# Attention with scores made twice, keys on partitions for the exponentials, and fp32 projections

### What does this kernel compute?

```python
x = x + tanh(g_xattn) * attention(layernorm(x), ctx, ctx, mask)      # softmax(q k^T / sqrt(32) + mask) v, then w_o
x = x + tanh(g_ffn) * ffn(layernorm(x))

def fp4_quant_dequant(x):      # blocks of 16 along the last axis
    scale = maximum(max(abs(xb)) / 6.0, 1e-12)
    return GRID[searchsorted(MID, abs(xb / scale))] * sign(xb) * scale
def fp4_linear(x, w): return fp4_quant_dequant(x) @ fp4_quant_dequant(w).T
def ffn(x): return fp4_linear(silu(fp4_linear(x, w_gate)) * fp4_linear(x, w_up), w_down)      # 512 -> 1408 -> 512
```

### Which lines change?

Scores are made twice. The first set, rows on partitions, serves the maxima alone. TensorE turns these and adds them, negated, to a second set that has keys on partitions; ScalarE takes the exponential of 512 columns at a time into the layout that the product with the values reads, so nothing is turned. The sums over keys come from products with a matrix of zeros and ones, VectorE inverts them, and TensorE spreads them over a head's 32 rows. Both projections are one fp32 product each, without halves. The second layer normalisation is on ScalarE (mean, subtraction, sum of squares), and its reciprocal deviation is applied after the gate and up products. The loads come in a new order, and every engine's list of stages is new.

```diff
 SP_ORDER = """
-load*3 turn load*2 turn*3 load*3 turn*3 load*2 turn load turn load turn load turn*2 load*2 turn*2 load*2 turn*6
+x gates x mask ctx wk wq load*4 wv load*2 turn load turn wo load turn load turn*3 load*2 turn load*2 turn*2 load*2 turn load
+turn*2 load*2 turn*3 load turn load turn*4
 """
...
                 def query(m):
-                    pe.wait_ge(wq_split, m + 1)
-                    pe.wait_ge(xt_split, NT)
+                    if m == 0:
+                        pe.wait_ge(wq_loaded, 16)
+                        pe.wait_ge(x_copied, NT)
                     part = slice(m * P, (m + 1) * P)
                     for c in range(DC):
-                        for w, a, first in ((wq_hi, xt_hi, True), (wq_hi, xt_lo, False), (wq_lo, xt_hi, False)):
-                            last = nc.tensor.matmul(ps[:, m, 0:ROWS], w[:, c, part], a[:, c, :], start=(c == 0 and first),
-                                                    stop=(c == DC - 1 and w is wq_lo))
+                        last = nc.tensor.matmul(ps[:, m, 0:ROWS], wq[:, c, part], xt[:, c, :], start=(c == 0), stop=(c == DC - 1))
                     last.then_inc(q_done, 1)
...
+                def turn_maxima(t):
+                    pe.wait_ge(max_ready, 4 * t + 4)
+                    turn_tile(0, neg_max[:, t % 2], 1).then_inc(max_turned, 1)
+
+                def exponents(t):
+
+                    if t == 0:
+                        pe.wait_ge(heads_ready, 8)
+                    pe.wait_ge(max_copied, t + 1)
+                    tile = slice(t * P, (t + 1) * P)
+                    for r in range(4):
+                        nc.tensor.matmul(ps[:, r, :], bias[:, t, :], ident_b[:].unsqueeze(1).broadcast_to([P, 4, P]),
+                                         start=True, stop=False, skip_group_check=True)
+                    for c in range(DC):
+                        for r in range(4):
+                            s = slice(r * HD, (r + 1) * HD)
+                            nc.tensor.matmul(ps[:, r, c * P:(c + 1) * P], k_t[s, c, :], q[s, c, tile], start=False, stop=False,
+                                             skip_group_check=True)
+                    for c in range(DC):
+                        for r in range(4):
+                            s = slice(r * HD, (r + 1) * HD)
+                            last = nc.tensor.matmul(ps[:, r, c * P:(c + 1) * P], head_rows[s, c:c + 1].broadcast_to([HD, KEYS]),
+                                                    neg_t[s, t % 2], start=False, stop=(c == DC - 1), skip_group_check=True)
+                            if c == DC - 1:
+                                last.then_inc(exponents_ready, 1)
+
+                def sum_p(t):
+
+                    pe.wait_ge(exp_done, 4 * t + 4)
+                    if t >= 1:
+                        pe.wait_ge(x1_done, t)
+                    else:
+                        pe.wait_ge(v_copied, 1)
+                    for c in range(4):
+                        for r in range(4):
+                            last = nc.tensor.matmul(ps[r * HD:(r + 1) * HD, X_BANK, 0:P], head_cols[:, c], pt[t % 2][:, r, c * P:(c + 1) * P],
+                                                    start=(c == 0), stop=(c == DC - 1), skip_group_check=True)
+                    last.then_inc(p_summed, 1)
                 def weigh_v(t):
-                    pe.wait_ge(p_copied, 4 * t + 4)
+                    pe.wait_ge(exp_done, 4 * t + 4)
                     if t == 0:
                         pe.wait_ge(k_copied, 1)
                         pe.wait_ge(v_copied, 1)
                     else:
-                        pe.wait_ge(o_ready, t)
+                        pe.wait_ge(o_copied, t)
                     for c in range(4):
                         for r in range(4):
                             h = 4 * c + r
                             last = nc.tensor.matmul(ps[r * HD:(r + 1) * HD, O_BANK, c * P:(c + 1) * P], v[:, h * HD:(h + 1) * HD],
-                                                    pt[:, r, c * P:(c + 1) * P], start=True, stop=True, skip_group_check=True)
+                                                    pt[t % 2][:, r, c * P:(c + 1) * P], start=True, stop=True, skip_group_check=True)
                     last.then_inc(p_used, 1)
-                def turn_inverses(t):
-
-                    pe.wait_ge(inv_spread, t + 1)
-
-                    if t >= 1:
-                        pe.wait_ge(x1_done, t)
-                    else:
-                        pe.wait_ge(v_copied, 1)
-                    turn_tile(X_BANK, inv_den, DC).then_inc(inv_turned, 1)
+                def spread_inverses(t):
+
+                    pe.wait_ge(inv_ready, t + 1)
+                    for c in range(DC):
+                        last = nc.tensor.matmul(ps[:, X_BANK, c * P:(c + 1) * P], head_spread[:, c], inv_den[:], start=(c == 0), stop=(c == DC - 1),
+                                                skip_group_check=True)
+                    last.then_inc(inv_spread, 1)
                 def project_out(j):
                     t, half = divmod(j, 2)
                     if j == 0:
-                        pe.wait_ge(wo_split, DC)
+                        pe.wait_ge(wo_loaded, 16)
                     if half == 0:
-                        pe.wait_ge(ot_split, t + 1)
+                        pe.wait_ge(o_ready, t + 1)
                     for c in range(half * DC // 2, (half + 1) * DC // 2):
-                        for a, w, first in ((ot_hi, wo_hi, True), (ot_hi, wo_lo, False), (ot_lo, wo_hi, False)):
-                            last = nc.tensor.matmul(ps[:, X_BANK, :], a[:, c, :], w[:, c, :], start=(c == 0 and first),
-                                                    stop=(c == DC - 1 and a is ot_lo))
+                        last = nc.tensor.matmul(ps[:, X_BANK, :], ot[t % 2][:, c, :], wo[:, c, :], start=(c == 0), stop=(c == DC - 1))
...
+                def maxima_copy(t):
+                    act.wait_ge(max_turned, t + 1)
+                    if t >= 2:
+                        act.wait_ge(exponents_ready, 4 * t - 4)
+                    nc.scalar.activation(neg_t[:, t % 2], ps[:, 0, 0:P], ACT.Copy).then_inc(max_copied, 1)
+
                 def exps(n):
                     t, r = divmod(n, 4)
-                    act.wait_ge(max_ready, n + 1)
-                    if t >= 1:
-                        act.wait_ge(p_turned, n - 3)
+                    act.wait_ge(exponents_ready, n + 1)
                     if t >= 2 and r == 0:
-                        act.wait_ge(inv_ready, t - 1)
-                    for c in range(4):
-                        hd = 4 * c + r
-                        last = nc.scalar.activation(prob[:, r, c * KEYS:(c + 1) * KEYS], ps[:, r, c * KEYS:(c + 1) * KEYS], ACT.Exp,
-                                                    bias=neg_max[:, t % 2, hd:hd + 1], scale=1.0, accum_out=den[:, t % 2, hd:hd + 1])
-                    last.then_inc(exp_done, 1)
-
-                def p_copy(n):
-                    act.wait_ge(p_turned, n + 1)
-                    if n >= 4:
-                        act.wait_ge(p_used, n // 4)
-                    nc.scalar.activation(pt[:, n % 4], ps[:, n % 4, :], ACT.Copy).then_inc(p_copied, 1)
-
-                def spread_inverses(t):
-                    act.wait_ge(inv_ready, t + 1)
-                    if t >= 1:
-                        act.wait_ge(inv_turned, t)
-                    nc.scalar.activation(inv_den[:].rearrange("p (h d) -> p h d", d=HD),
-                                         inv_head[:, t % 2].unsqueeze(2).broadcast_to([P, HEADS, HD]), ACT.Copy).then_inc(inv_spread, 1)
-
-                def inverses_copy(t):
-                    act.wait_ge(inv_turned, t + 1)
+                        act.wait_ge(p_used, t - 1)
+                        act.wait_ge(p_summed, t - 1)
+                    nc.scalar.activation(pt[t % 2][:, r], ps[:, r, :], ACT.Exp).then_inc(exp_done, 1)
+
+                def o_copy(t):
+                    act.wait_ge(p_used, t + 1)
                     if t >= 1:
                         act.wait_ge(o_ready, t)
-                    nc.scalar.activation(den_t, in_chunks(X_BANK), ACT.Copy, scale=O_SCALE).then_inc(inv_copied, 1)
+                    nc.scalar.activation(o_raw, in_chunks(O_BANK), ACT.Copy).then_inc(o_copied, 1)
+
+                def ffn_x(t):
+                    act.wait_ge(x1_done, t + 1)
+                    if t >= 2:
+                        act.wait_ge(xqu["divided"], t - 1)
+                    nc.scalar.activation(xn[:, t % 2], x1[:, t, :], ACT.Copy, scale=1.0 / D, accum_out=f_mean[:, t:t + 1]).then_inc(f_mean_ready, 1)
+                    act.wait_ge(f_mean_ready, t + 1)
+                    nc.scalar.activation(xn[:, t % 2], x1[:, t, :], ACT.Identity, bias=f_mean[:, t:t + 1], scale=-1.0).then_inc(f_xn_ready, 1)
+
+                def ffn_square(t):
+                    act.wait_ge(f_xn_ready, t + 1)
+                    if t >= 1:
```

(129 more changed lines are left out.)

154 lines of the change are left out of this document (55 added, 99 removed).

### Where does the old version spend its time?

The page is one execution under the profiler, slowest core; times in us unless marked ns, Lnnn a source line. Parts: engine busy times, 40 slices in busy tenths (PEclk is TensorE's granted clock), DMA queues, the critical chain, the costliest instruction groups (busy, mean ns, idle before and its releaser), DMA issues.

```text
span 207.2 us, 3195 instructions; the slowest of 8 cores (203.8 to 207.2 us)
## 1 busy us (share of the span) xinstructions
PE 161.9 (78%) x984; PEld 86.9 (42%) x984; DVE 170.2 (82%) x314; ACT 112.4 (54%) x299; POOL 149.1 (72%) x119
## 2 busy tenths in 40 slices
PE   0035999865769596397937997999998999999893
PEld 0033944431636254244412443454544456554451
DVE  0679984885897969969799599998999999999772
ACT  2008153999798989977525244626344645362310
POOL 1024092998868696994878959989978999987410
PEclk9999999996799979769995799999999999999999
DMA  5799977067550804770082612663916227033022
GB/s 121 222 348 347 255 228 204 2 129 180 100 101 4 189 14 103 161 143 3 0 153 63 140 51 58 164 130 90 193 33 127 74 53 141 12 76 76 2 100 108
DMA packets 52609, 24.33 MB, mean 117 GB/s; under 512 B 35312, under 2 KB 50672, under 8 KB 52080
## 3 DMA queue, kind: packets, MB, share of 16 engines
q1 hardware_dynamic: 52592, 24.12, 48.1%
HBM read 14.42 MB, written 1.05 MB: 75 GB/s over the span
## 4 chain that ended last, share of the span: by engine, by line
PE 36%; ACT 16%; DVE 16%; issue 11%; POOL 10%; DMA 6%; SPq 4%; ACTq 0%; DVEq 0%; POOLq 0%
PE ps L610 11%; PE ps L636 9%; DMA early<-proj_dram 6%; PE ps L580 6%; ACT probabilities L714 5%; PE ps L500 5%; ACT ps L299 3%; DVE w_level L306 3%; PE ps L511 3%; DVE ps L273 3%; POOL w_halves L465 2%; PE ps L362 2%; ACT w_halves L703 2%; DVE w_level L313 2%; POOL projections L451 2%
## 5 line engine op out<-in xcount | busy, mean ns | idle before, releaser
L610 PE MATMUL ps<-wgu,fx_hi 128*128 128x512 f16 (+1 forms) x192 | 55.7, 373 | 3.0 <-DVE fx_lo L862 2.5
L461 POOL TENSOR_TENSOR w_level<-w_level,w_scale 128x1024 f32<-128x1024 f32 (+2 forms) x20 | 34.1, 1711 | 13.9 <-DVE w_level L313 13.8
L362 PE MATMUL ps<-ident,probabilities 128*128 128x128 f32 x124 | 21.5, 307 | 24.9 <-DVE probabilities L786 15.0
L465 POOL TENSOR_TENSOR w_halves<-w_level,w_halves 128x1024 f16<-128x1024 f32 (+2 forms) x20 | 36.0, 1805 | 4.4 <-ACT w_halves L703 4.2
L289 POOL TENSOR_TENSOR w_value<-w_raw,w_inverse 128x1024 f32<-128x1024 f32 (+2 forms) x20 | 34.0, 1700 | 5.0 <-DVE w_inverse L282 4.2
L610 PE MATMUL ps<-wgu,fx_lo 128*128 128x512 f16 (+1 forms) x96 | 35.7, 372 | 0.0
L299 ACT ACTIVATE ps<-w_value 128x512 f32<-128x512 f32 (+1 forms) x34 | 20.5, 602 | 23.0 <-DVE w_level L313 13.4
L636 PE MATMUL ps<-wd,projections 128*128 128x512 f16 x132 | 30.3, 379 | 1.9 <-DVE x L904 1.9
L306 DVE SCALAR_TENSOR_TENSOR w_level<-ps,w_value 128x512 f32<-128x512 f32 (+1 forms) x34 | 22.3, 655 | 8.7 <-ACT ps L299 7.0
L362 PEld LDWEIGHTS ps<-ident,probabilities 128*128 128x128 f32 x124 | 16.1, 156 | 31.3 <-issue 13.4
L610 PEld LDWEIGHTS ps<-wgu,fx_hi 128*128 128x128 f16 x192 | 18.8, 100 | 22.7 <-issue 3.2
(11 more groups left out here) (88 smaller groups left out, 267.0 us busy)
## 6 DMA issues: line engine op xcount, KB each, us to landing
w_raw<-w_all_dram SPq DMA_DIRECT2D x30, 256.0 KB, 4.0
projections<-proj_dram SPq DMA_DIRECT2D x2, 1024.0 KB, 12.3
early<-proj_dram SPq DMA_DIRECT2D x2, 1024.0 KB, 12.8
x<-x_dram SPq DMA_DIRECT2D x2, 512.0 KB, 6.3
out_dram<-xn SPq DMA_DIRECT2D x4, 256.0 KB, 2.2
w_raw<-w_all_dram SPq DMA_DIRECT2D x4, 192.0 KB, 2.5
context<-mask_dram SPq DMA_DIRECT2D x1, 256.0 KB, 8.2
context<-ctx_t_dram SPq DMA_DIRECT2D x1, 256.0 KB, 10.9
```

What stands on the lines that cost most here:

```text
L362: last = nc.tensor.transpose(ps[:, bank, c * P:(c + 1) * P], src[:, c * P:(c + 1) * P], ident[:])
L461: nc.gpsimd.tensor_tensor(level, level, per_block(w_scale[:, k % DEPTH], n), ALU.mult).then_inc(wqu["scaled"], 1)
L465: nc.gpsimd.tensor_tensor(w_half(k, 1), w_final(k), w_half(k, 0), ALU.subtract).then_inc(w_split, 1)
L610: last = nc.tensor.matmul(ps[:, 2 * (i % 2) + side, 0:n * P], a[:, t, c, :], wgu[:, side, u0:u0 + n, c, part], start=(c == 0 and first), s ...
```

### What were the times without the change?

| | |
|---|---|
| median of 3 runs | 210.57 us (209.08 to 210.92) |
| profiled execution | 209.06 us, span of its slowest core 207.2 us |
| busy: TensorE, VectorE, ScalarE, GpSimd | 161.9, 170.2, 112.4, 149.1 us |
| ScalarE, copies of turned probabilities (L722) | 9.8 us, 16 of 662 ns |
| ScalarE, accumulator reads (L714) | 15.1 us, 64 of 236 ns |
| ScalarE: L728, L735, L674, L654, L658, L662 | 2.8, 2.3, 2.6, 2.3, 2.4, 2.6 us |
| VectorE: L792, L804, L847, L855 | 2.5, 2.6, 2.8, 2.4 us |
| TensorE: bias L532, weighted values L557 | 6.0, 4.3 us |
| DMA issues | projections 1024 KB each, a weight chunk of 2 units 512 KB |

### What was expected?

The prediction took no engine alone as the limit from 42 to 60 us, ScalarE closest, and TensorE later. It summed 210.6 - 2 (queries) + 2 (tiles) - 8 (idling) = 202.6 us, predicting 202.5 us, 194 to 210 us.

### What happened to the run time?

The kernel now needs 6.6% less time.

The kernel with the change takes 196.0 us (195.64 and 196.36), against 209.8 us for the kernel before (median of four, 208.62 to 210.92): 13.8 us less, a ratio of 0.934, with a 95% interval of 0.923 to 0.945. The kernel before was also run beside each experiment; its medians there were 209.2 and 210.2 us, so differences of about 1 us between runs of different rounds say nothing. (The kernel quantises 20 chunks of weights, not 18 as said further up.)

The account below looks back on a forecast made before the run.

Parts of the forecast that it names:

- ScalarE comes closest to a limit from 42 to 60 us: Attention, 42 to 60 us: no engine alone at its limit; ScalarE busy 16.76 of 18 us, TensorE 10.48, alternating with GpSimd.
- About 41 us come off ScalarE: ScalarE: exponentials save 27 us, copies, inverses and fp16 halves 25 us; second normalisation and new copies give back 11.
- Queries end 2 us sooner: Before attention: key weights some 6 us sooner, fp32 queries 4 us more on the path; net 2 us sooner.
- Over four tiles TensorE has 2 us more to do: Attention tiles: 5.5 us of transposes go per tile; second bias, scores, maxima and sums come; 2 us more over four tiles.
- Of 21.5 us in which TensorE idles between 42 and 120 us, 8 come back: TensorE, 42 to 120 us: 8 of 21.5 us idle recovered, as VectorE and GpSimd stay busy with weights.
- The gain is how much sooner the gate and up products begin in earnest: Feed-forward part: TensorE is the limit from 110.62 us, so the gain is how much sooner that point comes.
- The granted clock has no term in the sum: TensorE, 42 to 60 us: clock averaging 0.81 was noted, but the sum gave it no time.
- The other side, weights that arrive late: Attention tiles: longer serial chain and later weight chunks, nothing recovered, 214 us; chance of slower 0.09.

### Why was the prediction right on the direction and short on the size?

The change gained 13.8 us (209.8 to 196.0 us), where 8 us had been forecast. The main cause: the new attention layout took the exponentials' cost off ScalarE, and ScalarE's free time was used to relieve VectorE, which is 96% busy from 42 to 110 us. With the second normalisation back on VectorE, and all else as after, the kernel took 203.5 instead of 196.0 us, for 7.7 us of VectorE's time (2.3 of them spent held up beside GpSimd). The same move in the kernel before, where ScalarE was busy for 93% of the time from 42 to 60 us, made it slower (216.2 against 210.2 us, one execution). Then 4.3 us hang on the new order of loads (200.35 us with the old one). With both put back the kernel took 208.2 us, only 1% under the kernel before: the layout and the fp32 projections buy little by themselves, and the layout's worth is the room on ScalarE that the normalisation moved into. The fp32 projections alone, in the kernel before, won nothing (207.3 and 208.4 us on two cores that took 205.5 and 204.7 us before).

Point by point:

- **ScalarE comes closest to a limit from 42 to 60 us, and TensorE alternates with it.** Right. ScalarE was busy for 16.76 of 18 us; adding the normalisation's 9.0 us to it in that kernel cost some 6 us, though VectorE had 5.1 us less to do.
- **About 41 us come off ScalarE.** Wrong in size: its busy time fell from 112.4 to 90.7 us, by 21.7. The exponentials' 22.6 us and their accumulator reads' 15.1 us were added, but the trace shows them overlapping, a pair every 0.34 us, so that the 64 pairs kept ScalarE busy for 23.4 us and not 37.7. The 16 wide exponentials take 598 ns each and 8.3 us in all. The other 5 us of the difference were not traced.
- **Queries end 2 us sooner: keys start 6 us sooner, and the fp32 queries cost 4 us more.** Half right. The queries took 13.9 us against 10.5 us, close to the 14.5 forecast. The keys began at 17.7 instead of 20.2 us, because the mask, the first normalisation and 16 transposes became the last thing waited for, and the key products took 4.0 instead of 5.5 us. Net 0.6 us. By the Trainium skill, "FP8 and Floating Point Precision", section TensorE Precision Notes, a true fp32 product is four passes of the array. The trace agrees: 0.87 us for each of these against 0.216 us for an fp16 product of the same size.
- **Over four tiles TensorE has 2 us more to do.** Undersized, by a misread row. The transposes of the probabilities were taken as 32 records and 5.5 us for each tile; they were 16 records and 2.8 us, 11.1 us in all. The new groups (second bias and scores, maxima and their transposes, sums, spreading) take 23.2 us, the transposes and turned inverses that go took 14.2 us: 9 us more. This went into time in which TensorE had waited.
- **Of 21.5 us in which TensorE idles between 42 and 120 us, 8 come back.** Undersized. It idles 7.9 us there after the change, so 13.6 came back; the extra work for the tiles takes up much of that, and two stages more of gate and up products, 5.2 us, are behind TensorE when the chain takes them up. The reason given for the small figure, that VectorE and GpSimd stay busy with weights, was the right limit, but the change itself moves work off that limit, and the prediction gave the 7 us that VectorE loses no worth in time. VectorE's total fell by 10.0 us.
- **The gain is how much sooner the gate and up products begin in earnest.** Missed in about half. Of 13.5 us of span, 6.2 were won by that point (1.0 us sooner and 5.2 us of work further on) and 7.3 behind it: TensorE's waits there, all for VectorE, fell from 3.7 to 0.05 us, and it was busy for 3.6 us less, 2.8 of them by its clock (1.00 instead of 0.97).
- **The granted clock has no term in the sum.** This is the step that failed outright. The clock of 0.81 was read and then left out. In the kernel before it fell to 0.50 four times behind idle TensorE; after the change it stays at 1.00 without being aimed at. With TensorE's waits filled by 104 products that nobody reads, and nothing else changed, the kernel before took 204.7 to 205.1 us, a ratio of 0.974 (0.963 to 0.985), with the clock at 0.991 on the mean. The Trainium skill, "TensorE: Matmul & The Clock Gate", section What's actually happening, has the clock fall to 1.2 GHz when TensorE was idle and rise to 2.4 GHz when it was busy. The trace agrees: 0.50 of full speed behind idle stretches before, 1.00 from 42 to 60 us with the waits filled.
- **The other side, weights that arrive late.** Did not come about: TensorE waited 0.6 us in all ahead of the gate and up products.

That the time came out within the stated range, 194 to 210 us, owes something to chance: the tiles' work on TensorE was put too low, and the clock and VectorE's relief at nothing, and these errors worked against each other.

The effects overlap in part (less idling is what keeps the clock up), so the clock's 5.4 us and the other parts are not to be added; with loads and normalisation put back the clock was already at 0.975 to 1.00, and the kernel still took 208.2 us. The lists were not made anew for any experiment; what a kernel with its own lists would lose without a part may be less.

### What carries over to other kernels?

Put every move of work against the engine that limits the stage after the change, not before it: here 7.7 us on VectorE were worth 7.5 us once VectorE was 96% busy, and less than nothing while ScalarE had no room for them. Give the granted clock a term of its own wherever the windows show it under 1.00 behind idle TensorE, and test it by filling the waits with products of no use. Add busy times of one engine only after a look at whether its instructions overlap, and count a row's records against the program before dividing by them.

### What was not expected of the hardware?

- Adding work made the kernel faster: 104 products of 256 bf16 columns, 13.5 us of busy time on TensorE, brought the ratio to 0.974.
- An exponential of 128 columns with its sum took 395 ns and its accumulator read 236 ns, yet a pair started every 0.34 us. One of 512 columns took 598 ns, and four of them 2.05 us, so one started about every 0.48 us (worked out): four times the columns cost 1.4 times the time between two starts.
- The subtraction of the mean on VectorE (512 columns, float32) took 0.48 us with GpSimd idle, and 1.11 and 2.15 us when it started during a GpSimd product of two SBUF tensors, 1024 columns wide; both times it ended 0.3 us after that product. All eight cores show the same times. No experiment took GpSimd's products away.
- The products for the keys took 4.0 us in the kernel after, 5.5 us in the kernel before and 6.4 us with the old order of loads, all at a clock of 1.00. The DMA shares beside them were 0.77, 0.98 and 1.01, and their weight loads took 192, 310 and 333 ns at the median. The loads' share in this was not tested by itself.
